# Bias products of a mixture of experts: float32 against stacked fp16 halves, and another engine for the last wait

## The diff under test

`b2` and the combination weights are each split into fp16 halves on GpSimd, scaled by powers of two. The halves of `b2` are stacked to 24 rows (high, high, low; two small DMAs put the second and third group in place), those of the weights to 24 columns (high, low, high). One fp16 matmul per tile then gives the three partial products. The transposes of the weights become fp16 matmuls with an fp16 identity. No warm-up matmuls stand between the bias products; behind them stand 50 in place of 6. VectorE makes all four additions in a row, ahead of the first low parts. The last wait for the scatters moves from GpSimd's queue to SyncE's.

```diff
+        b2_halves = sb("b2_halves", [3 * E, D], F16)
+        comb_halves = sb("comb_halves", [P, TT, 3, E], F16)
...
-        combT = kvT_all[0:E, :]
+        combT = kvT_all[0:3 * E, 0:N // 2].bitcast(F16)
...
+            sp.wait_ge(b2_high_ok, 1)
+            sp.dma_start(b2_halves[E:2 * E, :], b2_halves[0:E, :]).then_inc(b2_copied, 16)
+            sp.wait_ge(b2_low_ok, 1)
+            sp.dma_start(b2_halves[2 * E:3 * E, :], b2_low[:, :]).then_inc(b2_copied, 16)
...
             for n in range(STG + 1, NW):
                 load_weights(n)
+            sp.wait_ge(added, 32 * E)
...
-                nc.scalar.copy(combT[:, half * 4 * P:(half + 1) * 4 * P], bank[half][0:E, :]).then_inc(combT_ok, 1)
+                nc.scalar.copy(combT[:, half * 4 * P:(half + 1) * 4 * P], bank[half][0:3 * E, :]).then_inc(combT_ok, 1)
...
-                pg.tensor_scalar(b2_sb[:, :], b2_sb[:, :], H_SCALE * W_SCALE, 0.0, ALU.mult,
-                                 ALU.add).then_inc(b2_ok, 1)
+                pg.tensor_scalar(b2_sb[:, :], b2_sb[:, :], B2_SCALE, 0.0, ALU.mult, ALU.add).then_inc(b2_ok, 1)
+                pool.wait_ge(b2_ok, 1)
+                pg.tensor_copy(b2_halves[0:E, :], b2_sb[:, :]).then_inc(b2_high_ok, 1)
+                pool.wait_ge(b2_high_ok, 1)
+                pg.tensor_tensor(b2_low[:, :], b2_sb[:, :], b2_halves[0:E, :], ALU.subtract).then_inc(b2_low_ok, 1)
+                pool.wait_ge(ident_ok, 1)
+                pg.tensor_copy(identh[:, :], ident[:, :]).then_inc(identh_ok, 1)
...
                 pg.tensor_tensor(comb[:, t, :], wmask[:, t, 0, :], wmask[:, t, 1, :], ALU.add).then_inc(comb_ok, 1)
+                pool.wait_ge(comb_ok, k + 1)
+                link(pg.tensor_scalar(lgc[:, t, :], comb[:, t, :], H_SCALE * W_SCALE * COMB_SCALE, 0.0, ALU.mult, ALU.add))
+                link(pg.tensor_copy(comb_halves[:, t, 0:3:2, :], lgc[:, t, :].unsqueeze(2).broadcast_to([P, n, 2, E])))
+                pg.tensor_tensor(comb_halves[:, t, 1, :], lgc[:, t, :], comb_halves[:, t, 0, :],
+                                 ALU.subtract).then_inc(halves_ok, 1)
...
-            pool.wait_ge(added, 32 * E)
...
-                v.tensor_tensor(xs[:, HB * b:HB * b + HB, :].rearrange("p a b -> p (a b)"),
-                                xs[:, HB * b:HB * b + HB, :].rearrange("p a b -> p (a b)"),
-                                bank[BIAS_BANK[b]][:, :], ALU.add).then_inc(bias_ok, 1)
-
-            add_bias(0)
-            add_bias(1)
+                v.scalar_tensor_tensor(out=xs[:, HB * b:HB * b + HB, :].rearrange("p a b -> p (a b)"),
+                                       in0=bank[BIAS_BANK[b]][:, :], scalar=1.0 / (B2_SCALE * COMB_SCALE),
+                                       in1=xs[:, HB * b:HB * b + HB, :].rearrange("p a b -> p (a b)"),
+                                       op0=ALU.mult, op1=ALU.add).then_inc(bias_ok, 1)
+
+            for b in range(B):
+                add_bias(b)
             dve.wait_ge(gathers_sent, 1)
             low_part(0, 0)
             low_part(0, 1)
-            add_bias(2)
             dve.wait_ge(rows_out, 16 * B)
             token_low(0)
-            add_bias(3)
             low_part(1, 0)
             low_part(1, 1)
...
-                pe.wait_ge(comb_ok, k + 1)
+                pe.wait_ge(identh_ok, 1)
+                pe.wait_ge(halves_ok, k + 1)
                 for i in GROUPS[k]:
-                    m = pe.transpose(bank[k][0:E, i % 4 * P:i % 4 * P + P], comb[:, i, :], ident[:, :])
+                    m = pe.matmul(bank[k][0:3 * E, i % 4 * P:i % 4 * P + P],
+                                  comb_halves[:, i, :, :].rearrange("p k e -> p (k e)"), identh[:, :], start=True, stop=True)
                 m.then_inc(comb_t, 1)
...
-            pe.wait_ge(b2_ok, 1)
+            pe.wait_ge(b2_high_ok, 1)
+            pe.wait_ge(b2_copied, 32)
             pe.wait_ge(combT_ok, 2)
             for i in range(TT):
                 o = i % HB * D
-                keep_warm(3)
-                m = pe.matmul(bank[BIAS_BANK[i // HB]][:, o:o + D], combT[:, i * P:i * P + P], b2_sb[:, :],
+                m = pe.matmul(bank[BIAS_BANK[i // HB]][:, o:o + D], combT[:, i * P:i * P + P], b2_halves[:, :],
                               start=True, stop=True)
...
-            keep_warm(6)
+            keep_warm(50)
```

More of the change, by code:

```diff
@@ L30 @@
 H_SCALE = 2.0 ** 6
+B2_SCALE = 2.0 ** 6
+COMB_SCALE = 2.0 ** 12
 LN_EPS = 1e-5
@@ L93, in gated_block @@
         b2_sb = sb("b2_sb", [E, D], F32)
+        b2_halves = sb("b2_halves", [3 * E, D], F16)
+        b2_low = sb("b2_low", [E, D], F16)
+        comb_halves = sb("comb_halves", [P, TT, 3, E], F16)
+        identh = sb("identh", [P, P], F16)
         b1_rows = sb("b1_rows", [E * FC, P], F32)
@@ L136, in gated_block @@
         comb = sb("comb", [P, TT, E], F32)
+        lgc = sb("lgc", [P, TT, E], F32)
         idv = sb("idv", [P, TT], F32)
@@ L249, in gated_block @@
         b2_ok = sem("b2_ok")
+        b2_high_ok = sem("b2_high_ok")
+        b2_low_ok = sem("b2_low_ok")
+        b2_copied = sem("b2_copied")
+        identh_ok = sem("identh_ok")
+        halves_ok = sem("halves_ok")
         comb_t = sem("comb_t")
```

## The program it belongs to

```python
x = x + tanh(g_xattn[0]) * attention(layernorm(x), ctx_512, ...)     # x: (4, 256, 256)
# feed-forward part, x := layernorm(x) as 1024 rows of D = 256; E = 8 experts, F = 1024, K = 2
gate_probs = softmax(x @ gate_w + gate_b)
weights, selected = top_k(gate_probs, K)
weights = weights / sum(weights)
comb = zeros((n, E)).at[arange(n)[:, None], selected].set(weights)
h = gelu(einsum('nd,edf->enf', x, w1) + b1[:, None, :])
expert_out = einsum('enf,efd->end', h, w2) + b2[:, None, :]
out = einsum('ne,end->nd', comb, expert_out)        # holds comb @ b2
x = x + tanh(g_ffn[0]) * out
```

## The kernel as it stood

| | |
|---|---|
| time, median of 3 runs | 180.56 us (179.31 to 180.96) |
| profiled execution: time / span | 179.81 us / 178.0 us |
| TensorE busy | 163.5 us (92%) |
| VectorE, ScalarE, GpSimd busy | 119.0, 103.5, 86.4 us |
| granted TensorE clock, 45.40 to 48.30 us | 1.00 |
| granted TensorE clock, 48.30 to 55.60 us | 0.51 |
| granted TensorE clock, 59 to 171.2 us | 1.00 |
| gathered pairs from issue to landing, 40 to 70 us | 3.5 us (median of 6) |
| trial gather (L778) from issue to landing | 3.3 us |

### Its profile

How to read it: one execution, slowest core, us unless ns; L and a number is a source line. 1 busy time by engine, 2 the same in 40 slices (tenths; PEclk the granted TensorE clock), 3 DMA queues, 4 the chain that set the end, 5 groups by cost and what they waited for, 6 DMA issues and landing times.

```text
span 178.0 us, 4435 instructions
## 1 busy us (share of the span) xinstructions
PE 163.5 (92%) x1572; PEld 136.2 (77%) x1572; DVE 119.0 (67%) x301; ACT 103.5 (58%) x249; POOL 86.4 (49%) x95
## 2 busy tenths in 40 slices
PE   6999999889999999899999899999999999998900
PEld 5766678887546989788889788988888989887700
DVE  0476688679580999965999972997981994590000
ACT  2346687599901387927488845759754791842100
POOL 5002153584470502454838766849765707436430
PEclk9999999999955999999999999999999999999975
DMA  5369950045159574556988988558979102222350
GB/s 144 110 220 294 370 185 4 0 122 154 29 132 303 192 256 141 175 175 125 303 264 207 303 235 178 182 151 247 260 201 213 23 11 32 31 34 31 37 66 4
DMA packets 24800, 27.33 MB, mean 154 GB/s; under 512 B 4954, under 2 KB 20002, under 8 KB 24770
## 3 DMA queue, kind: packets, MB, share of 16 engines
q1 hardware_dynamic: 19490, 21.08, 36.7%
q0 software_dynamic: 3856, 5.33, 17.2%
q10 hardware_dynamic: 1424, 0.54, 1.1%
HBM read 21.26 MB, written 5.69 MB: 151 GB/s over the span
## 4 chain that ended last, share of the span: by engine, by line
PE 59%; DVE 19%; issue 6%; ACT 5%; POOL 3%; DMA 2%; ACTq 0%; DVEq 0%; POOLq 0%
PE bank L1460 23%; PE bank L1452 9%; PE bank L1220 8%; DVE wlo L1041 7%; PE bank L1422 4%; POOL out_rows L814 3%; DVE xn L1123 2%; PE bank L1273 2%; DVE xs L1123 2%; PE bank L1261 2%; PE bank L1320 2%; DMA out_rows<-sim,ids 2%; ACT shared L586 2%; ACT whi L520 2%; PE bank L1250 2%
## 5 line engine op out<-in xcount | busy, mean ns | idle before, releaser
L586 ACT ACTIVATE shared<-bank,b_sb 128x256 f32<-128x256 f32 (+1 forms) x96 | 33.0, 429 | 13.6 <-DVE xs L1123 5.1
L1041 DVE SCALAR_TENSOR_TENSOR wlo<-stage,whi 128x1024 f16<-128x1024 f32 x32 | 37.6, 1219 | 3.0 <-ACT whi L520 3.0
L814 POOL DMA_INDIRECT out_rows<-sim,ids x14 | 25.3, 1809 | 23.3 <-ACT sim L612 17.4
L520 ACT ACTIVATE whi<-stage 128x1024 f16<-128x1024 f32 x32 | 31.9, 1051 | 0.0
L795 POOL DMA_INDIRECT xg<-xn_rows,ids x16 | 19.4, 1215 | 14.0 <-DVE xlo L1103 6.2
L1220 PEld LDWEIGHTS bank<-ones 128*128 128x128 bf16 x272 | 19.3, 111 | 8.9 <-issue 6.8
L1220 PE MATMUL bank<-ones 128*128 128x128 bf16 x272 | 23.7, 241 | 1.7 <-POOL ident L699 1.7
L1460 PE MATMUL bank<-whi,xs 128*128 128x256 f16 x128 | 21.6, 272 | 0.5 <-ACT sim L612 0.5
L1460 PE MATMUL bank<-whi,xn 128*128 128x256 f16 x128 | 21.6, 273 | 0.0
L803 POOL DMA_INDIRECT ctx_sb<-xn_rows,ids x8 | 11.5, 1440 | 15.9 <-DVE neggamma L1115 15.0
L1452 PE MATMUL bank<-sim,whi 128*128 128x256 f16 x64 | 17.5, 273 | 0.0
(11 more groups left out here) (177 smaller groups left out, 358.3 us busy)
## 6 DMA issues: line engine op xcount, KB each, us to landing
stage<-in_L_ffn_w SPq DMA_DIRECT2D x64, 256.0 KB, 4.3
xs<-in_x SPq DMA_DIRECT2D x4, 256.0 KB, 6.5
xn_rows<-xn SPq DMA_DIRECT2D x4, 256.0 KB, 2.2
out_rows<-xs SPq DMA_DIRECT2D x4, 256.0 KB, 5.1
xn_rows<-xg SPq DMA_DIRECT2D x1, 528.0 KB, 7.8
out_rows<-xg SPq DMA_DIRECT2D x1, 512.0 KB, 8.2
out_rows<-sim,ids POOLq DMA_INDIRECT x17, 4.6
ctx_sb<-in_ctx ACTq DMA_DIRECT2D x2, 128.0 KB, 4.9
```

Source lines behind the costliest of these rows:

```text
L520: nc.scalar.activation(whi[:, e, which, r], w_stage(i)[:, r], ACT.Copy, scale=W_SCALE).then_inc(hi_ok, 1)
L586: return nc.scalar.activation(dst, src, ACT.Gelu_apprx_tanh, bias=b1_sb[:, e * FC + f:e * FC + f + 1], scale=1.0 / (X_SCALE * W_SCALE))
L814: pool.indirect_dma_start(out=out, out_offset=rows_of(e * JT + t), in_=ysb[e][:, t, :], in_offset=None, compute_op=ALU.add).then_inc(added ...
L1041: v.scalar_tensor_tensor(out=wlo[:, e, which, r], in0=w_stage(i)[:, r], scalar=W_SCALE, in1=whi[:, e, which, r], op0=ALU.mult, op1=ALU.sub ...
```

## Timing with the edit

Faster: a run takes 2.6% less time than it did.

The changed kernel takes 175.49 us (median of 4, 175.38 to 176.03) against 180.44 us: a ratio of 0.974, 95% interval 0.9689 to 0.9791. Its profiled execution took 175.49 us with a span of 173.7 us, 4.3 us shorter than the span before; the profiled execution of the kernel before was 0.6 us faster than that kernel's median, so the traces hold 4.3 of the 4.95 us between the medians. In the traces the gain has two halves of about 2 us, one at the start of the experts and one behind the last scatter.

The account below looks back on a forecast made before the run. TensorE was taken to bound the kernel once the experts start, so the first product's start matters. Sum: 180.56 - 2.7 (earlier start) + 0.5 (clock) - 0.4 (tail) = 178.0 us, range 175.8 to 180.3.

Parts of the forecast that it names:

- The step that failed: End of kernel: with SyncE waiting, GpSimd's closing steps come off the last 6.80 us where nothing computes; put at 0.4 us.
- the bias products would leave the path: Before the experts: eight fp16 products take 0.9 us, bias ends near 46.5 us, gathered rows become the limit; gain 2.7 us.
- GpSimd's halves would cost about 1 us each time: GpSimd ahead of the gathers: three more small operations behind each half of the weights, about 1 us per half.
- the first gather was not 1.3 us later, as forecast: GpSimd's first gather, which waited for the row numbers: moves from 46.72 to about 48 us, pair landing near 53.5 us.
- The trial gather was expected right behind the halves: GpSimd's trial gather: moves from 41.78 to about 43.9 us and lands about 3.3 us later.
- Half a microsecond was taken off for a falling clock: TensorE before the experts: clock falls while it waits behind its 50 warm-up matmuls, a loss of 0.5 us.
- 2.2 us net were forecast there: Start of the experts: first product at 56.3 us, a gain of 2.7 us, less 0.5 us for the clock.
- The strongest way to the other side: First gathers delayed over 3 us, past 50 us; half-clock first products cost 1.5 us: about 181.5 us. Slower by over 1%: 0.08.

## Afterwards

### Why the prediction was wrong in size, and what it had right

The main cause of the measured gain is double: the first expert product starts 2.02 us earlier (58.92 to 56.90 us), and the program ends 2.25 us sooner behind its last scatter (8.41 to 6.16 us), because GpSimd no longer makes the last wait and can run its closing step, called DRAIN in the trace, beside the last transfer: behind the landing this step stood for 3.9 us before and 2.0 us after. The 110.6 us between are the same. The forecast of 178.0 us (175.8 to 180.3) missed 175.49 us because of the second half: with 2.2 us in place of 0.4 the forecast's own sum gives 176.2 us, inside the range.

- The step that failed: what comes off the last 6.8 us when SyncE waits for the scatters in GpSimd's place, GpSimd's closing steps, was put at 0.4 us, and no row was given for it. It is worth five times that. With the wait alone moved to SyncE, the old kernel took 177.47 us against 179.53 us and its tail, from the start of the last scatter to the end, was 6.04 us; with it put back on GpSimd, the new kernel's tail was 8.11 us; with it on ScalarE, 6.02 us. GpSimd is not slow to see the landing (about 4 us behind the scatter's start, as SyncE) but slow in what follows: the trace of the old kernel has GpSimd's DRAIN of 3.91 us from 173.8 us on, between the landing and the end. In the changed kernel GpSimd begins it at 168.3 us, ahead of the landing, and ends it 2.0 us behind the landing.
- That the bias products would leave the path and the gathered rows become the limit was right. Eight fp16 products took 1.04 us (0.9 was forecast), and TensorE's wait ahead of the transposes ended on the gather. So a stage 9 us shorter gave 2 us.
- That GpSimd's halves would cost about 1 us each time was right (38.43 to 39.42 us and 42.41 to 43.65 us), but the first gather was not 1.3 us later, as forecast, but 3.1. The trial gather was expected right behind the halves, near 43.9 us; GpSimd stood still for 2.86 us instead, started it at 46.52 us, and the real gather had to wait for its landing: 49.80 us in place of 46.72. The rows landed at 54.5 us; 53.5 was forecast. With the trial gather issued early, at 17.52 us, the real gather started at 46.42 us with the same halves to make, the first product at 54.47 us, and the kernel took 173.17 us against 179.53 us. What held GpSimd still for 2.86 us is not shown.
- Half a microsecond was taken off for a falling clock. The clock did fall, to 0.50 from 48 to 51 us, but the 50 warm-up matmuls, run while TensorE had to wait for the rows anyway, had it at 1.00 from 52 us on (with the last wait put back on GpSimd it came back only between 54 and 55 us, with it on ScalarE near 54 us, still ahead of the first product). The way from the transposes to the first product fell from 2.79 to 2.33 us: a gain of 0.46 us, where a loss was forecast. With 6 warm-up matmuls in place of 50 it was 3.04 us, at 0.50.
- These errors at the start cancelled: 2.2 us net were forecast there, 2.02 measured. The rows landed 1 us later than forecast, and the way from there was 1 us shorter than forecast with its loss for the clock, so the agreement is luck.
- The strongest way to the other side, gathers pushed past 50 us with products at half clock, came half true: the first gather was 3.1 us later and the pair's second started at 51.06 us, but the first products ran at full clock. The later gathers cost about 2 us of the gain and not the whole.
- fp16 was not needed for the early start. In the old kernel without the warm-up matmuls between them, the float32 bias products took 3.7 us in place of 10, the first product started at 53.78 us in place of 58.92, and the kernel took 176.42 us against 180.12 us, with the last wait still on GpSimd. Of the 5.1 us won at the start 2.0 were lost again ahead of the last scatter, 1.3 of them at half clock in the first 24 products.

### What to carry to other kernels

When a stage is cut out of one engine's queue, the gain is the distance to the next thing that the stage behind it waits for; trace that thing's own chain, issue by issue, and see what the change adds to it. Warm-up matmuls belong where the engine waits anyway, not between products that something waits for. And look at which engine makes the last wait, and at what that engine still has to do behind it: where the profile has empty microseconds behind the last transfer, read the closing steps of the block, and give the wait to an engine whose own closing steps are short, which is one line of the kernel.

### What the runs showed of the hardware that was not expected

- GpSimd as the engine of the last wait costs 2.0 to 2.4 us here: from the start of the last scatter to the end it was 8.41, 8.11 and 8.29 us in three kernels with the wait there, and 6.16, 6.04, 5.95 and 6.14 us with SyncE, 6.02 us with ScalarE. Its closing DRAIN took 3.91 us in each of the three, begun when the landing had been seen. In the five others it began 3.0 to 3.4 us ahead of that moment and ended 2.0 us behind it, and all engines left the block within 0.3 us of its end. Why a DRAIN begun early ends 2.0 us behind the landing, and one begun behind it takes 3.91 us, is not shown. The Trainium skill (Runtime: NRT & Kernel Launch, "The ~15µs preamble/postamble breakdown") lists a barrier behind the kernel of about 1.5 us that waits for all engines; no row here shows that barrier, and the DRAINs stand at a line of the kernel itself.
- GpSimd stood still from 43.66 to 46.52 us ahead of the trial gather, with nothing of the program to wait for, while VectorE wrote the placement tiles until 45.34 us and the row numbers until 46.12 us. In the three other runs that issue this gather at the same place it stood 2.44, 2.73 and 3.00 us. Ahead of the same gather it stood 0.60 us in the kernel before and 0.20 us when it was issued at 17.52 us. The Trainium skill (GPSIMD Engine Reference, "1. Specifications") says that GpSimd shares its SBUF interfaces with VectorE, with contention when VectorE runs an instruction in a 2-port perf mode or with two SBUF inputs; the trace agrees in time, but no run here isolates it, so this is argued, not shown.
- The granted clock fell to 0.50 between 47 and 50 us with either bias: in the kernel before with TensorE busy in all of every microsecond from 46 us on, with 8-row float32 products and warm-up matmuls, and in the kernels with shorter bias products in or right behind the idle time that follows them. Without warm-up matmuls in between, the float32 products were over (48.7 us) before it fell.
